# Edge counting for a graph kernel: 64 blocks of 16 destinations instead of 8 blocks of 128, with one-hots stored number by number

**Profiler page.** One profiled execution on the slowest core, in us unless ns is written; L12 is line 12 of the kernel. 1 busy time (PEld: TensorE's weight loads), 2 busy tenths in 40 slices (PEclk: granted clock), 3 DMA queues, 4 the chain that ended last, 5 costly groups with the idle time before them and its releaser, 6 DMA issues.

```text
span 1072.9 us, 16408 instructions
## 1 busy us (share of the span) xinstructions
PE 930.7 (87%) x4692; PEld 610.1 (57%) x4693; DVE 424.7 (40%) x943; ACT 203.2 (19%) x393; POOL 206.0 (19%) x267
## 2 busy tenths in 40 slices
PE   4977789999899989799999999899963889999991
PEld 2422258778644465476776677577641336847780
DVE  5887652556782122221122211211214884422112
ACT  2387652001200001111111111111110111211110
POOL 1000000000067301111112211211216870020003
PEclk9988886999999989899999999999995999999996
DMA  8999940001334428898779998997875550057975
GB/s 326 396 386 386 385 168 1 1 30 49 158 145 186 147 83 289 299 371 278 258 249 334 384 343 275 368 351 302 307 266 161 162 154 1 1 195 271 341 270 177
DMA packets 74322, 248.20 MB, mean 231 GB/s; under 512 B 13071, under 2 KB 13711, under 8 KB 64416
## 3 DMA queue, kind: packets, MB, share of 16 engines
q1 hardware_dynamic: 53584, 200.08, 51.3%
q0 software_dynamic: 18816, 44.05, 12.2%
q10 hardware_dynamic: 1872, 3.41, 0.8%
HBM read 164.94 MB, written 83.36 MB: 231 GB/s over the span
## 4 chain that ended last, share of the span: by engine, by line
PE 74%; DVE 10%; DMA 8%; issue 6%; ACT 1%; POOL 1%; DVEq 0%; POOLq 0%; SPq 0%; ACTq 0%
PE ps L1186 60%; PE ps L1232 5%; PE ps L1365 4%; DMA zone<-sorted_in 3%; DMA ring<-in_we 2%; DVE xnT L873 2%; PE ps L1268 2%; DVE xres L1101 2%; PE ps L1367 1%; PE ps L1197 1%; DMA zone<-slot_out,gki 1%; DMA xres<-in_x 1%; DVE stats L767 1%; DVE mT L895 0%; DMA slot_out<-xnT 0%
## 5 line engine op out<-in xcount | busy, mean ns | idle before, releaser
L1186 PE MATMUL ps<-zone 128*128 128x128 f32 (+4 forms) x1200 | 219.9, 370 | 28.0 <-DVE zone L793 14.7
L1186 PEld LDWEIGHTS ps<-zone 128*128 128x128 f32 (+1 forms) x1200 | 147.0, 176 | 86.4 <-issue 73.3
L517 POOL DMA_DIRECT2D slot_out<-xnT x128 | 73.7, 576 | 365.8 <-ACT xnT L576 358.5
L1028 DVE TENSOR_TENSOR zone<-zone,ps 128x256 f32<-128x256 f32 (+1 forms) x49 | 23.0, 470 | 219.1 <-ACT zone L664 219.1
L1186 PE MATMUL ps<-ring,zone 128*64 128x256 f32 (+1 forms) x568 | 104.5, 433 | 4.3 <-issue 3.0
L510 POOL DMA_INDIRECT slot_in<-xn,dki x48 | 47.6, 992 | 310.0 <-issue 309.7
L1186 PE MATMUL ps<-zone,ring 128*128 128x128 f32 (+1 forms) x704 | 97.8, 297 | 3.1 <-DMA ring<-in_we 2.0
L1186 PEld LDWEIGHTS ps<-zone,ring 128*128 128x128 f32 x704 | 94.4, 191 | 7.0 <-issue 6.6
L1017 DVE COPY zone<-ps 128x512 f32<-128x512 f32 (+1 forms) x77 | 58.0, 753 | 90.8 <-PE ps L1365 51.7
L576 ACT ACTIVATE xnT<-ps 128x512 f32<-128x512 f32 (+1 forms) x109 | 59.2, 543 | 178.6 <-PE ps L1186 119.9
L1232 PE MATMUL ps<-xnT,zone 128*128 128x512 bf16 x270 | 73.3, 423 | 21.0 <-issue 11.8
(11 more groups left out here) (224 smaller groups left out, 951.0 us busy)
## 6 DMA issues: line engine op xcount, KB each, us to landing
ring<-in_we SPq DMA_DIRECT2D x39, 1536.0 KB, 8.6
zone<-in_we SPq DMA_DIRECT2D x32, 1536.0 KB, 9.5
slot_in<-zone SPq DMA_DIRECT2D x1, 24576.0 KB, 68.0
slot_out<-zone SPq DMA_DIRECT2D x1, 16384.0 KB, 110.6
zone<-slot_in SPq DMA_DIRECT2D x36, 256.0 KB, 7.5
spare<-in_we SPq DMA_DIRECT2D x6, 1536.0 KB, 9.3
slot_out<-xnT POOLq DMA_DIRECT2D x54, 128.0 KB, 7.2
zone<-slot_in SPq DMA_DIRECT2D x46, 128.0 KB, 7.4
```

The costliest lines, as they stand in the source:

```text
L517: pool.dma_start(rows_, src).then_inc(o_stored[u], 16)
L1028: v.tensor_tensor(act[:, u, :, 0:n], sil[:, u, :].rearrange("p (f n) -> p f n", f=KF)[:, :, 0:n], ps[:, 2 * u + 1, 0:KF * CAP].rearrange(" ...
L1186: return t_.matmul(o, l, r, start=start, stop=stop)
```

**Timings so far.**

| what | value |
|---|---|
| median of 3 runs | 1074.06 us (1067.83 to 1075.36) |
| the profiled execution's own time | 1074.55 us |
| its span in the trace | 1072.9 us |
| mean granted TensorE clock | 0.943 of full speed |
| TensorE busy (PE) | 930.7 us, 87% |
| VectorE busy (DVE) | 424.7 us, 40% |
| ScalarE busy (ACT) | 203.2 us, 19% |

**Computes.**

```python
h = x @ W + b
row, col = (edge_index[0], edge_index[1])
adj = jnp.zeros((N, N), dtype=h.dtype)
adj = adj.at[row, col].set(1.0)
adj = adj.at[col, row].set(1.0)
adj = adj + jnp.eye(N, dtype=h.dtype)
row_sum = adj.sum(axis=1, keepdims=True)
adj = adj / jnp.maximum(row_sum, 1.0)
out = diffusion_weights[0] * h
cur = h
for i in range(STEPS):
    cur = adj @ cur
    out = out + diffusion_weights[i + 1] * cur
return jax.nn.relu(out)
```

**Modification.** The counts are laid out anew: PSUM holds 64 slots of 64 columns, one for each block of 16 destinations. A chunk's weights are now the one-hots of the source's low 7 bits, and its moving operand is the 64-column one-hot of a key, 4 times the destination in its block plus the source's upper bits within the half. One-hots are made in batches of 32 chunks, with the chunk innermost, so that a chunk's operand is read with a step of 32 elements. ScalarE makes no one-hots. There are 64 head products for each half, 16 numbers are loaded at a time, and the loops are unrolled. The evacuated counts lie transposed; TensorE transposes them to get mT, and VectorE adds the two. The first expert weights are loaded after the adjacency is ready, as their memory holds one-hots until then.

```diff
+            def onehots(o, values, first_value):
+                width = o.shape[1]
+                v.tensor_tensor(o, values.unsqueeze(1).broadcast_to([P, width, BATCH]), steps16[:, first_value:first_value + width, :],
+                                ALU.is_equal).then_inc(oh_ready, 1)
...
-            def onehot_src(u, h, s_):
-                v.tensor_scalar(ohs[:, u, :], iota[:, h * 512:(h + 1) * 512], s_, None, ALU.is_equal).then_inc(oh_ready, 1)
...
+            for j in range(1, NBATCH):
+                chunks_lo(j)
+                chunks_key(0, j)
+            heads_key(1, 0)
+            heads_key(1, 1)
+            for j in range(NBATCH):
+                chunks_key(1, j)
+            evac_back(0)
...
+            def counts_and_sum(a):
+                ve.wait_ge(mt_done, a + 1)
+                q = 2 * (a % 4)
+                back = backT[a // HS][:, a % HS, :].bitcast(F32)
+                v.tensor_copy(mT[:, a, 512:1024], ps[:, q + 1, :])
+                v.tensor_tensor(S[:, a, 512:1024], ps[:, q + 1, :], back[:, 512:1024], ALU.add)
+                ve.wait_ge(cnt_copied, a + 1)
+                v.tensor_tensor(S[:, a, 0:512], ps[:, q, :], back[:, 0:512], ALU.add).then_inc(sum_ready, 1)
...
+            def outer(o, lo, key, first):
+                return t_.matmul(o, lo, key, start=first, stop=False, skip_group_check=True)
+            def heads(h):
+                outer(slots[:, 0, :], zerob, iota[:, 0:KB], True)
+                for b in range(1, NB):
+                    outer(slots[:, b, :], hd_lo[:, b // BATCH, :, b % BATCH], hd_key[h][:, b // BATCH, :, b % BATCH], b % (NB // NT) == 0)
+            def chunks(h, j, loaded):
+                for c in range(j * BATCH, (j + 1) * BATCH):
+                    block_ = (loaded[c % (2 * BATCH) // PACK] // NB ** (c % PACK)) % NB
+                    last = outer(slots[:, bass.ds(block_, 1), :].rearrange("p o n -> p (o n)"), oh_lo[:, c // BATCH, :, c % BATCH], oh_key[h][:, c // BATCH, :, c % BATCH], False)
+                return last
...
-                    outer(ohd[:, c, :], ohs[:, (NT + c) % OHB, :],
-                          ps[:, bass.ds(bank, 1), :].rearrange("p o n -> p (o n)"), False)
...
+            for j in range(NBATCH):
+                pe.wait_ge(oh_ready, 4 + 2 * (j + 1))
+                if j % 2 == 0:
+                    loaded = block_numbers(j)
+                last = chunks(0, j, loaded)
+            last.then_inc(m_done, 1)
...
-                q = 2 * (a % 4)
-                for h in range(2):
-                    add(ps[:, q + h, :], identr[:], mT[:, a, h * 512:(h + 1) * 512], True, False)
-                    for b in range(4 * h, 4 * h + 4):
-                        last = add(ps[:, q + h, (b % 4) * P:(b % 4 + 1) * P], mT[:, b, a * P:(a + 1) * P], identr[:], False, b % 4 == 3)
+                for b in range(NT):
+                    last = t_.matmul(ps[:, q + b // HS, b % HS * P:(b % HS + 1) * P], backT[b // HS][:, b % HS, a * P:(a + 1) * P], identr[:],
+                                     start=True, stop=True, skip_group_check=True)
```

More of the change, by code:

```diff
@@ L22 @@
 EC = NE // P
[L23 to L28, removed]
+NB = 64
+BN = N // NB
+HS = NT // 2
+KB = BN * HS
+BATCH = 32
+NBATCH = EC // BATCH
+PACK = 4
 ER = 4
 STEPS = 3
-OHS = NT + EC
 E0 = 64
@@ L87, in build @@
             pass
+        with nc.sbuf_tensor("heads_mem", [P, 8192], F32) as heads_mem:
+            pass
         mT = sb("mT", [P, NT, N], F32R)
@@ L90, in build @@
         onesr = sb("onesr", [P, 2], F32R)
-        ring = sb("ring", [P, 2, WROW])
+        with nc.sbuf_tensor("ring", [P, 2, WROW], F32) as ring:
+            pass
+        sb("under_w0", [P, KD * D])
+        back0 = sb("back0", [P, HS, N], F32R)
         ident = sb("ident", [P, P])
@@ L100, in build @@
         viol = sb("viol", [1, 1], I32)
-        words = sb("words", [1, EC // RING], I32)
+        words = sb("words", [1, EC // PACK], I32)
         b0b = sb("b0b", [P, D])
@@ L128, in build @@
         d1i = sb("d1i", [P, NT], U32)
-        ohd = zone[:, 0:8192].bitcast(BF16).rearrange("p (c n) -> p c n", c=EC)
         xnT_words = xnT[:].rearrange("p k n -> p (k n)")
-        ohs = xnT_words.bitcast(BF16).rearrange("p (b n) -> p b n", b=OHB)
-        ohx = zone[:, 19456:19968].bitcast(BF16).rearrange("p (b n) -> p b n", b=NT)
+        ring_words = ring[:].rearrange("p u n -> p (u n)")
+        oh_lo = zone[:, 0:8192].bitcast(BF16).rearrange("p (j n c) -> p j n c", j=NBATCH, c=BATCH)
+        key_words = (ring_words[:, 2048:6144], xnT_words)
+        oh_key = [w.bitcast(BF16).rearrange("p (j n c) -> p j n c", j=NBATCH, c=BATCH) for w in key_words]
+        hd_lo = heads_mem[:, 0:4096].bitcast(BF16).rearrange("p (j n c) -> p j n c", j=NB // BATCH, c=BATCH)
+        hd_key = [heads_mem[:, 4096 + 2048 * h:6144 + 2048 * h].bitcast(BF16).rearrange("p (j n c) -> p j n c", j=NB // BATCH, c=BATCH) for h in range(2)]
+        steps16 = zone[:, 12288:14400].bitcast(F16).rearrange("p (n c) -> p n c", c=BATCH)
+        backT = [back0[:], cur1_lo[:].rearrange("p i d -> p (i d)").rearrange("p (b n) -> p b n", b=HS)]
         pair_f = zone[:, 16384:16640].rearrange("p (t c) -> p t c", t=2)
@@ L210, in build @@
         h_done, h_evac, h_hi, h_lo, h_term = [sem(n) for n in ("h_done", "h_evac", "h_hi", "h_lo", "h_term")]
-        oh_ready, oh_used, oh_act, sq_ready = [sem(n) for n in ("oh_ready", "oh_used", "oh_act", "sq_ready")]
-        src_ready, on_ready, x_done = sem("src_ready"), sem("on_ready"), sem("x_done")
+        oh_ready = sem("oh_ready")
         banks_free = sem("banks_free")
@@ L287, in by_size @@
                     work(P)
-        def act_tiles(h, c):
-            return sum(u % OHB in ACT_TURNS[h] for u in range(c))
         def when_few(eng, size, work):
@@ L323, in _ @@
                 sp.dma_start(sorted_out[t * P:(t + 1) * P, :], zeros[:, 0:D]).then_inc(zeroed, 16)
-            sp.wait_ge(h_done, NT)
+            sp.wait_ge(adj_ready, NT)
             for u in range(2):
@@ L433, in _ @@
             pool.memset(segs8[:], 1.0)
+            pool.memset(pack_w, 0.0)
             link(pool.memset(ident[:], 0.0))
+            pool.iota(steps16, pattern=[[1, P + HS], [0, BATCH]], base=0, channel_multiplier=0, allow_small_or_imprecise_dtypes=True)
             pool.affine_select(out=ident[:], in_=ident[:], compare_op=ALU.not_equal, fill=1.0, base=0, pattern=[[-1, P]], channel_multiplier=1)
             pool.affine_select(out=tri[:], in_=tri[:], compare_op=ALU.is_ge, fill=0.0, base=-1, pattern=[[1, P]], channel_multiplier=-1)
+            for i in range(PACK):
+                link(pool.affine_select(out=pack_w, in_=pack_w, compare_op=ALU.not_equal, fill=float(NB ** i), base=-i, pattern=[[-PACK, EC // PACK]], channel_multiplier=1))
             pool.memset(segs[:].rearrange("p (i e) -> p i e", e=E0)[:, :, 0:1], 0.0)
@@ L458, in landed @@
                     pool.wait_ge(g_dma, gd[0])
[L460 to L499, removed]
@@ L500, in _, with sort_by @@
-                gd[0] += 16 * P
-                landed(pool.dma_start(pair_i[:], moved.rearrange("(c j) t -> c j t", j=P)))
+                def sort_by(unit):
+                    done(pool.tensor_copy(g_dst, pair_i[:, :, 1]))
+                    if unit < P:
+                        for b in range(1, NT):
+                            done(pool.tensor_scalar(g_rest, g_dst, float(P), None, ALU.is_ge))
+                            done(pool.tensor_scalar(g_rest, g_rest, -float(P), None, ALU.mult))
+                            done(pool.tensor_tensor(g_dst, g_dst, g_rest, ALU.add))
+                    for b in range(NT):
+                        done(pool.tensor_scalar(g_mask[:, b, :], g_dst, float(unit * b), None, ALU.is_ge))
+                    for b in range(NT - 1):
+                        done(pool.tensor_tensor(g_mask[:, b, :], g_mask[:, b, :], g_mask[:, b + 1, :], ALU.subtract))
+                    done(pool.tensor_copy(g_scan[:, 0], g_mask))
+                    z, d = 0, 1
+                    while d < P:
+                        done(pool.tensor_tensor(g_scan[:, 1 - z, :, d:P], g_scan[:, z, :, d:P], g_scan[:, z, :, 0:P - d], ALU.add))
+                        done(pool.tensor_copy(g_scan[:, 1 - z, :, 0:d], g_scan[:, z, :, 0:d]))
+                        z, d = 1 - z, 2 * d
+                    done(pool.tensor_copy(g_sum, g_scan[:, z, :, P - 1]))
+                    for b in range(NT):
+                        landed(pool.dma_start(block_tot[b, :].rearrange("(q o) -> q o", o=1), g_sum[:, b:b + 1]))
+                    landed(pool.dma_start(g_tot, block_tot.rearrange("b q -> (b q)").partition_broadcast(P)))
+                    done(pool.affine_select(out=g_bef, in_=g_tot, compare_op=ALU.is_ge, fill=0.0, base=-1, pattern=[[0, NT], [-1, P]], channel_multiplier=1))
+                    d = P // 2
+                    while d:
+                        for t in (g_tot, g_bef):
```

(247 more changed lines are left out.)

41 lines of the change are left out of this document (17 added, 24 removed).

**Outcome.** Run time went down by 1.0%.

The kernel with the change takes 1060.83 us (median of 17 runs, 1053.79 to 1067.71) against 1073.88 us (17 runs, 1062.6 to 1084.11): a ratio of 0.9897, 95% interval 0.9868 to 0.9927, so about 11 us faster (8 to 14); the ratio compares the means of the fast runs, and the medians lie 13 us apart. Forecast were 1042 us, 32 us less: right in direction, nearly three times too much.

What follows compares the result with a forecast made beforehand. Serial counting before the diffusion was taken as the bound: heads 7, chunks 31, loads 22 and evacuations 7 us, 67 instead of 100; with sums plus 1, 32 us less, giving 1042 us, range 1022 to 1061.

Steps and rivals of the forecast that it cites:

- what bounds the stage: Where the change acts, the kernel runs one thing after another; counting costs 100 us of span, forecast 67 us after.
- the gain carries through: After counting and sums the diffusion follows directly, so the 32 us saved should reach the kernel's end.
- VectorE's batches: One-hot batches of 4096 on VectorE, 4.42 us before: about half in 16-bit runs, 20 us for the first half.
- the chunk product at 120 ns: Counting on TensorE: 256 chunks needing registers for the block, taken at 120 ns each, between 55 and 270: 31 us.
- evacuations: End of each counting half: two evacuations of the counts, 7 us together.
- the head product at 55 ns: Counting on TensorE: 128 heads at about 55 ns, priced from eight bf16 products with 64 columns: 7 us.
- The prediction's way to slower: TensorE's reads in steps of 32 are slow: 350 ns per product, 134 us for 384, about 1110 us; slower 0.05.
- number loads at 22 us: Counting on TensorE: four number loads, now of 16 words instead of 8, at 5.5 us each.
- the start: Counting begins at 51.66 us in the kernel before; the prediction names no shift of it.
- the sums: After counting: TensorE loses 512-column additions, VectorE gains two additions and copies; 20 us kept, plus 1.

**Why the prediction was right in direction and wrong in size.**

**The measured outcome.** The kernel got about 11 us faster (1.0%) because TensorE counts with less waiting and slightly shorter products; it got no faster than that because each of the 256 chunk products still costs 204 ns, the pace of the register work that takes its block number out of a packed word. Doing that work once for four chunks instead of for each, with all else left (edges then land in wrong blocks), brought the kernel to 1031.53 us, a further 29 us less than the 1060.83 of the change, and chunks to 113 to 126 ns; its diffusion began at 132.63 us instead of 157.38.

**Where the gain came from.** From the first to the last counting product, before and after (us, then PE busy and products, PEld, DVE, ACT, POOL, PEclk, DMA share, GB/s):

```profile
51.66:149.44 97.78, 74.03 (x274) 28.39 (x274) 72.17 (x229) 69.83 (x119) 0.00 (x0) 0.88 0.99 372
```

```profile
53.97:135.48 81.51, 68.03 (x384) 52.45 (x384) 24.29 (x24) 7.64 (x13) 0.00 (x0) 0.52 1.03 386
```

TensorE is busy for 74.0 of 97.8 us before, and for 68.0 of 81.5 us after. So the idle time falls from 23.8 to 13.5 us (10.3 us won) and the products lose 6.0 us. The waits for one-hots, 8.7 us before, are gone, and the first load of each half hides partly behind the heads that are queued: 1.66 us of idle instead of 4.26. The sums with the transpose take 19.2 instead of 21.8 us up to the diffusion's first matmul (2.6 won), and the counting begins 2.3 us later. 10.3 + 6.0 + 2.6 - 2.3 = 16.6 us, against a difference of the two profiled spans of 16.3.

**Right: what bounds the stage, and that the gain carries through.** The counting stands alone on the path, and the 16.6 us won at the diffusion's first matmul are the 16.3 us at the end.

**Right: VectorE's batches.** About half of 4.42 us was forecast for 4096 comparisons, 2.28 us measured; no chunk product waited for them. The rule in the Trainium skill, "VectorE: DVE Perf Modes", section "What auto-detection actually checks", is that a two-tensor operation works on two elements at a time if every tensor is 16-bit with a step of one; the trace agrees with its 2.28 us, against 4.42 before, when one operand was 32-bit and each of its values was repeated.

**Wrong, the failing step: the chunk product at 120 ns.** It was a guess between the 55 ns of a packed 64-column product and the 270 ns of the old chunks. It measured 204, so 256 of them cost 52 us and not 31: 21 us. With the other terms (heads 9 more, start 2 more, loads 11 less, evacuations 2 less, sums 4 less) that makes up the 15 us between the forecast of 32 and the 16.6 won at the diffusion's first matmul. The 270 ns gave no hint of the register work. They were a mean over both clocks: before the change, at a granted clock of 0.50, weight loads followed each other every 0.43 us, and at full clock 29 of them in 6.14 us, 212 ns each. The trace has one register instruction for each of the 256 chunk products before as well as after, of nearly the same length (median 127 and 115 ns). Before, the pace followed the clock, so the 512 columns set it and covered the register work. Narrowing the products to 64 columns shortened them only to that work.

These are the lines before the change, of the timeline of TensorE's weight loads and of the stretches (the columns as above; a count in brackets takes in what reaches over the stretch's edges):

```profile
86.01 0.15 PEld L1232 LDWEIGHTS ps<-xnT,zone 128*128 128x128 bf16 x1 [0.21 <-issue]
86.44 0.15 PEld L1232 LDWEIGHTS ps<-xnT,zone 128*128 128x128 bf16 x1 [0.28 <-issue]
...
92.04 6.14 PEld L1232 LDWEIGHTS ps<-xnT,zone 128*128 128x128 bf16 x29
```

```profile
85.00:91.00 6.00, 5.81 (x14) 2.12 (x15) 2.26 (x9) 2.91 (x5) 0.00 (x0) 0.50 1.04 390
```

And these are the register instructions before and after (count, then shortest, median and longest in ns):

```profile
L1232 PEldq FUSED_REGOPS  x256: 94/127/151, 60.6 to 148.8; - x128
```

```profile
L1235 PEldq FUSED_REGOPS  x256: 92/115/152, 63.4 to 135.0; - x128
```

**Wrong: the head product at 55 ns.** It measured 125 ns, so 128 heads cost 16 us instead of 7. The price had come from packed operands, and these are read in steps of 32 elements, 64 bytes. With both operands packed, heads took 56 ns at the same granted clock of 0.50; packed chunk products with fixed slots took 33 ns at 0.94. The slow clock, 0.52 over the counting against 0.88 before, isn't the reason: about 8 heads began in each microsecond on either side of the fall, and the table by microseconds has the same counts (10 or 11 products, with those that reach over an edge) at either clock:

```profile
56.00:57.00 1.00, 1.00 (x11) 1.00 (x9) 1.00 (x2) 0.00 (x0) 0.00 (x0) 1.00 1.04 391
57.00:58.00 1.00, 1.00 (x11) 1.00 (x9) 1.00 (x2) 0.00 (x0) 0.00 (x0) 0.51 1.04 389
58.00:59.00 1.00, 1.00 (x10) 1.00 (x9) 1.00 (x1) 0.00 (x0) 0.00 (x0) 0.50 1.02 383
```

The Trainium skill, "SBUF — State Buffer", section "Door 1: The DMA port swizzle", has a note that memory lines are 16 bytes long and that each access which crosses to a new line pays a penalty; the trace agrees, as every element of a stepped operand lies in a line of its own and a head costs 2.2 times the packed one at 0.50. The prediction's way to slower, 350 ns for each product because of stepped reads, was the right mechanism at three times its size, and it touches only the heads, since a chunk took 203 ns with packed operands too. Its total of 1110 us also set the 134 us of products against the whole 100 us of counting; with the forecast's own loads and evacuations it would have been about 1138.

**Wrong the other way: number loads at 22 us.** The four idle stretches add up to 10.7 us (1.66 + 3.58 + 1.70 + 3.73), although each load brings 16 words instead of 8. A load itself takes twice as long as before, 3.81 instead of 1.90 us, but the first of each half starts while heads still run. The loads before and after (count, then shortest, median and longest in ns, first and last start in us):

```profile
L1245 PEldq TENSOR_LOAD <-words x4: 1634/1900/2013, 55.9 to 128.4; - x4
```

```profile
L1252 PEldq TENSOR_LOAD <-words x4: 3652/3809/3842, 59.5 to 118.4; - x4
```

The shorter idle time made good half of what the chunks cost more.

**Missed: the start.** 51.66 us was carried over; it became 53.97, because VectorE's go-ahead for the edges moved from 18.7 to 24.2 us. GpSimd skips the code of the sort, which the change doubled: with one pass left out the go-ahead came at 18.96 us and the heads began at 51.88.

**Wrong by little: the sums.** One us more was forecast, 2.6 less came. TensorE's part fell from 20.27 to 13.89 us; VectorE and ScalarE then ran on for 5.35 us.

**Open.** The register instruction itself fills 115 of a chunk's 204 ns; what fills the rest, and why chunks of the second half (126 ns) are slower than those of the first (113 ns) once the pace is free, isn't shown.

**What to carry to other kernels.**

Before a product is made smaller, ask what runs beneath it: register work for one dynamic address hid behind 512 columns (212 ns at full clock) and became the new pace, at 204 ns. Price a product from a row with the same layout; 64 columns read in steps of 64 bytes took 113 ns where packed ones took 56 (both with packed weights at a granted clock of 0.50). But the step has to lie somewhere: VectorE's writes in steps of 128 or 256 bytes took about eight times the packed ones, so here the reader was the cheaper side.

**What was not expected of the hardware.**

- VectorE, writing bf16 with a step of 256 bytes, took 18.36 us for 4096 elements instead of 2.28; with a step of 128 bytes, 9.27 us for 2048 instead of 1.22.
- Heads with stepped operands kept their pace of about 8 per us while the granted clock fell from 1.00 to 0.50.
- Code that GpSimd only skips delayed its go-ahead by 5.3 us (24.24 against 18.96).
- With one register instruction for each product, 92 to 152 ns long, products of 64 columns kept a pace of 204 ns; with one for four products, 113 to 126 ns.
